# Attention scores from fp32r halves in the two row halves of the array instead of three bf16 parts over its rows

**Profile.** The page is one execution under the profiler, slowest core; times in us unless marked ns, Lnnn a source line. Parts: engine busy times, 40 slices in busy tenths (PEclk is TensorE's granted clock), DMA queues, the critical chain, the costliest instruction groups (busy, mean ns, idle before and its releaser), DMA issues. The chain is left out here.

```text
span 4315.3 us, 82614 instructions
## 1 busy us (share of the span) xinstructions
PE 4105.1 (95%) x23552; PEld 1868.9 (43%) x23552; DVE 3511.1 (81%) x6453; ACT 2585.6 (60%) x3018; POOL 567.8 (13%) x971
## 2 busy tenths in 40 slices
PE   7999994999999999999999999999999999889999
PEld 6778773222222222222222222222222222278888
DVE  6888884988888888888888888888888888367676
ACT  4444441366666666666666666666666666644454
POOL 3666665000000000000000000000000000011111
PEclk9999996799999999999999999999999999999999
DMA  3232325133023030321303023030311000011111
GB/s 100 93 111 97 105 95 108 18 47 44 23 29 44 8 44 5 46 33 16 46 5 44 15 37 44 8 44 5 47 27 22 17 5 15 25 64 63 63 68 40
DMA packets 159829, 190.98 MB, mean 44 GB/s; under 512 B 22305, under 2 KB 122273, under 8 KB 159777
## 3 DMA queue, kind: packets, MB, share of 16 engines
q1 hardware_dynamic: 159776, 190.31, 20.3%
HBM read 113.98 MB, written 75.50 MB: 44 GB/s over the span
## 5 line engine op out<-in xcount | busy, mean ns | idle before, releaser
L1124 DVE TENSOR_REDUCE b_maxes<-b_banks 128x1 f32<-128x512 f32 x4096 | 2557.0, 684 | 424.3 <-PE b_banks L993 409.8
L1097 ACT ACTIVATE b_probs<-b_banks 128x1024 f32<-128x1024 f32 x2048 | 1984.9, 1021 | 1014.9 <-PE b_banks L1049 1014.6
L993 PE MATMUL b_banks<-b_k_stack,b_q_stack 96*128 (+1 forms) x4096 | 1424.5, 387 | 72.9 <-DMA b_k_stack<-qk_dram 40.0
L1049 PE MATMUL b_banks<-b_q_stack,b_k_stack 99*128 (+1 forms) x4096 | 1222.1, 379 | 0.8 <-ACT b_probs L1097 0.2
L1010 PE MATMUL b_banks<-b_probs,b_v 128*32 128x512 f32 x8192 | 1091.7, 605 | 0.6 <-ACT b_probs L1097 0.6
L993 PEld LDWEIGHTS b_banks<-b_k_stack,b_q_stack 96*128 (+1 forms) x4096 | 319.8, 97 | 1258.5 <-DVE b_maxes L1124 690.7
L1049 PEld LDWEIGHTS b_banks<-b_q_stack,b_k_stack 99*128 (+1 forms) x4096 | 398.5, 98 | 491.2 <-ACT b_probs L1097 25.8
L974 POOL TENSOR_TENSOR b_shift_parts<-b_shift,b_one 128x16 bf16<-128x16 f32 x64 | 14.2, 221 | 2881.8 <-DVE b_shift L1127 2881.8
L1010 PEld LDWEIGHTS b_banks<-b_probs,b_v 128*32 128x32 f32 x8192 | 161.2, 108 | 420.2 <-issue 418.2
L192 PE MATMUL a_banks<-w_w_hi,a_hT_hi 128*128 128x256 f32 x512 | 148.0, 289 | 4.4 <-DVE a_hT_lo L320 4.1
L192 PE MATMUL c_banks<-w_w_hi,c_hT_hi 128*128 128x256 f32 x512 | 145.6, 284 | 2.1 <-issue 2.1
(11 more groups left out here) (171 smaller groups left out, 4181.6 us busy)
## 6 DMA issues: line engine op xcount, KB each, us to landing
qk_dram<-a_parts SPq DMA_DIRECT2D x16, 1536.0 KB, 5.9
b_q_stack<-qk_dram SPq DMA_DIRECT2D x96, 256.0 KB, 13.3
b_k_stack<-qk_dram SPq DMA_DIRECT2D x96, 256.0 KB, 15.0
v_dram<-a_v_sb SPq DMA_DIRECT2D x16, 1024.0 KB, 4.3
b_v<-v_dram SPq DMA_DIRECT2D x64, 256.0 KB, 3.2
ctx_dram<-b_ctx_sb SPq DMA_DIRECT2D x64, 256.0 KB, 2.4
c_raw<-ctx_dram SPq DMA_DIRECT2D x16, 1024.0 KB, 5.0
b_q_stack<-b_shift_t SPq DMA_DIRECT2D x768, 1.0 KB
```

The source lines that it names most:

```text
L993: pe.matmul(bank_of(place), q_stack[0:SR, bass.ds(at + (j * SEQ + tile * P), P)], k_stack[0:SR, bass.ds(slot + (j * SEQ + piece * CH), CH) ...
L1049: last = pe.matmul(banks[:, j, :], k_stack[:, bass.ds(kslot + (j * SEQ + kb * P), P)], q_stack[:, bass.ds(qat + j * SEQ, CH)], start=True, ...
L1097: act.activation(probs[:, kb % 2, 2 * half:2 * half + 2, :], banks[:, 2 * half:2 * half + 2, :], ACT.Exp, scale=SCORE_SCALE).then_inc(exp_ ...
L1124: dve.reduce_max(maxes[:, pair, piece:piece + 1], bank_of(place), axis=X).then_inc(freed_s, 1)
```

**Starting point.**

| what | value |
|---|---|
| measured time, median of 3 | 4320.39 us (4318.05 to 4320.8) |
| span of the profiled execution | 4315.3 us |
| TensorE busy (PE) | 4105.1 us, 95% |
| VectorE busy (DVE) | 3511.1 us, 81% |
| ScalarE busy (ACT) | 2585.6 us, 60% |
| GpSimd busy (POOL) | 567.8 us, 13% |
| row maximum reductions, DVE | 4096, 2557.0 us busy |
| exponentials, ACT | 2048, 1984.9 us busy |
| first product of the attention stage | at 750.55 us of the span |

**Reference program.**

```python
q = rope(proj(Wq, bq)); k = rope(proj(Wk, bk)); v = proj(Wv, bv)   # 16 heads of 16
scores = einsum('bhqd,bhkd->bhqk', q, k) * scale
ctx = einsum('bhqk,bhkd->bhqd', softmax(scores), v)
x = x + 0.5 * ffn(layernorm(x))
x = x + attention(layernorm(x))
x = x + 0.5 * ffn(layernorm(x))
```

**Patch.** The projection stage splits q and k into two fp32r halves instead of three bf16 parts, so two operations per tile on ScalarE or GpSimd are gone. Three products of halves are stacked over 48 rows, plus three rows for the maximum. Heads 0 and 2 of a group lie in partitions 0 to 63 and heads 1 and 3 in 64 to 127, so that two score products, or two products for the row maxima, form a pair in different row halves and different banks. A pair for the maxima is issued after one wait, for the later of its two banks. One such pair follows the first score pair of a block, and one follows the value products. The stacks keep two groups of heads instead of three, the loop is unrolled over eight passes, and the rows of the maximum are stored by four transfers per pass instead of twelve.

```diff
 VW = 32
 PARTS = 3
-
-Q_PART = (0, 0, 0, 1, 1, 2)
-K_PART = (0, 1, 2, 0, 1, 0)
-SR = HD * len(Q_PART)
-SHIFT_ROW = SR
+HALVES = 2
+
+Q_HALF = (0, 0, 1)
+K_HALF = (0, 1, 0)
+SR = HD * len(Q_HALF)
 STACK = SR + PARTS
-RING = 3
+ROWS_OF = (0, P // 2)
+PR = QUAD // 2
+RING = 2
...
-            def second_part_late(j, t):
-
-                pool.wait_ge(rest_s, j * TT + t + 1)
-                pool.tensor_tensor(parts[:, 1, :, t * P:(t + 1) * P], rest[:, t % 2, :, :],
-                                   w.consts[:, 3, 0:1].unsqueeze(2).to_broadcast([P, 4, P]), ALU.mult).then_inc(part1_late_s, 1)
...
             def step(i, front=False, back=False, late=False, ahead=False, load=False):
-                if late:
-                    for t in (TT - 2, TT - 1):
-                        second_part_late(i - 2, t)
-                        last_part(i - 2, t)
                 if ahead:
                     norm_root(pool, f, f.ln1, i + 1)
                 if back:
                     for t in range(TT):
                         rope_tile(i - 1, t)
-                        if t >= 2:
-                            last_part(i - 1, t - 2)
...
+            def qk_hi(j, t):
                 act.wait_ge(roped_t_s, j * TT + t + 1)
                 if t == 0:
-                    wait(act, parts_out_s, j * 16)
-                act.activation(parts[:, 0, :, t * P:(t + 1) * P],
-                               f.tr[t % 2].rearrange("p (c n) -> p c n", n=P), ACT.Copy).then_inc(part0_s, 1)
-
-            def second_part(j, t):
-                act.wait_ge(rest_s, j * TT + t + 1)
-                act.activation(parts[:, 1, :, t * P:(t + 1) * P], rest[:, t % 2, :, :], ACT.Copy).then_inc(part1_s, 1)
+                    wait(act, halves_out_s, j * 16)
...
+            def qk_lo(j, t):
+                dve.wait_ge(qk_hi_s, j * TT + t + 1)
+                dve.tensor_tensor(halves_r[:, 1, :, t * P:(t + 1) * P], f.tr[t % 2].rearrange("p (c n) -> p c n", n=P),
+                                  halves[:, 0, :, t * P:(t + 1) * P], ALU.subtract).then_inc(qk_lo_s, 1)
...
-    SLOT = QUAD * SEQ
+    SLOT = PR * SEQ
+    PAIRS = QUAD * TT
+    KP = SEQ // CH
+    PASSES = GROUPS * QC
+    PERIOD = RING * QC
+    NM = 3
+    TURN = 6
+    PLACES = PAIRS * KP + 2
+    AHEAD = 26
+    PER_PASS = PAIRS * KP + 1
+
     ident_b = sb("ident_b", [P, P], BF16)
-    q_stack = sb("q_stack", [STACK, RING * SLOT], BF16)
-    k_stack = sb("k_stack", [STACK, RING * SLOT], BF16)
+    q_stack = sb("q_stack", [P, RING * SLOT], F32R)
+    k_stack = sb("k_stack", [P, RING * SLOT], F32R)
     v_sb = sb("v", [P, KB, QUAD, VW])
...
@@ -873,39 +838,57 @@
     def done(n, place):
         if isinstance(n, int) and n == 0:
-            return place + 1 if place < TURN else place
+            return place if place <= TURN else max(place - 2, TURN)
         if isinstance(n, int) and n == PASSES:
-            return n * NU
-        return n * NU + place
+            return n * PER_PASS - 1 + (1 if place > TURN else 0)
+        return n * PER_PASS - 1 + (place if place <= TURN + 1 else place - 1)
     def bank_free(n, place):
-        first = isinstance(n, int) and n == 0
-        before = [p for p in range(place) if p % NM == place % NM and not (first and p == TURN)]
-        if isinstance(n, int) and n == PASSES:
-            return n * NU - 1
-        if before:
-            return done(n, before[-1])
-        return 0 if first else done(n - 1, max(p for p in range(NU) if p % NM == place % NM))
-
-
-    def slot_of(n):
-        return ((n // QC) % RING) * SLOT
+        if place >= NM:
...
+
+    def run(eng, step):
+
...
+            def load_half(stack, r, which, g, slot):
+                half = (K_HALF if which else Q_HALF)[r]
+                for par in range(2):
+                    rows = (g % QC) * (QUAD * HD) + (half * 2 + which) * D
+                    src = qk_dram[bass.ds(g // QC, 1), bass.ds(rows, QUAD * HD), :].rearrange(
+                        "b (pr par d) t -> par d (b pr) t", par=2, d=HD)[par]
+                    first = ROWS_OF[par] + HD * r
+                    dst = stack[first:first + HD, slot:slot + SLOT].bitcast(F32).rearrange("p (j t) -> p j t", j=PR)
+                    sp.dma_start(dst, src).then_inc(stack_s, 16)
+
+            def load_stacks(g, part):
...
-            def store_rows(n):
-
-                sp.wait_ge(freed_s, done(n + 1, TURN))
-                at = slot_of(n) + (n % QC) * CH
-                for c in range(PARTS):
-                    for j in range(QUAD):
-                        first = c * PAIRS + j * TT
-                        sp.dma_start(q_stack[SHIFT_ROW + c:SHIFT_ROW + c + 1, bass.ds(at + j * SEQ, CH)],
-                                     shift_t[first:first + TT, :]).then_inc(rows_s, 16)
+            def store_rows(n, part):
+
+                sp.wait_ge(freed_s, done(n + 1, TURN + 1))
+                for par in range(2):
+                    for j in range(PR):
+                        first = (par * PR + j) * PARTS * TT
+                        row = ROWS_OF[par] + SR
+                        at = slot_of(part) + j * SEQ + (part % QC) * CH
+                        sp.dma_start(q_stack[row:row + PARTS, at:at + CH].bitcast(F32),
+                                     shift_t[first:first + PARTS * TT, :].bitcast(F32)).then_inc(rows_s, 16)
             def store_ctx(m):
                 sp.wait_ge(ctx_s, m + 1)
...
-            def unit(n, place, slot, at):
-
-                pair, piece = divmod(place - (place > TURN), KP)
-                j, tile = divmod(pair, TT)
-                wait(pe, freed_s, bank_free(n, place))
-                pe.matmul(bank_of(place), q_stack[0:SR, bass.ds(at + (j * SEQ + tile * P), P)],
-                          k_stack[0:SR, bass.ds(slot + (j * SEQ + piece * CH), CH)],
+            def unit(n, part, place):
+
+                pair, par = divmod(place - (2 if place > TURN else 0), 2)
+                j, rest = divmod(pair, TT * KP)
+                tile, piece = divmod(rest, KP)
+                head = slot_of(part) + j * SEQ
+                rows = slice(ROWS_OF[par], ROWS_OF[par] + SR)
+                qat = head + (part % QC) * CH + tile * P
+                kat = head + piece * CH
+                pe.matmul(bank_of(place), q_stack[rows, qat:qat + P], k_stack[rows, kat:kat + CH],
                           start=True, stop=True).then_inc(user_s, 1)
...
                 pe.wait_ge(freed_s, bank_free(n, TURN))
                 pe.transpose(bank_of(TURN)[:, 0:P // 2].bitcast(BF16), shift_parts[:, :], ident_b[:, :]).then_inc(user_s, 1)
+
+            def max_pair(n, part, place):
+
+                if place == 0:
+                    if part % QC == 0:
+                        pe.wait_ge(stack_s, (n // QC + 1) * LOADS)
+                elif place == TURN:
+                    if not (isinstance(n, int) and n == 0):
+                        turn(n)
+                    return
+                wait(pe, freed_s, bank_free(n, place + 1))
+                unit(n, part, place)
+                unit(n, part, place + 1)
             def add_values(m, kb):
@@ -1011,69 +1009,54 @@
                                      start=(kb == 0), stop=(kb == KB - 1))
                 last.then_inc(pv_s, 1)
...
+            def scores(part, kb, j):
+
+                kat = slot_of(part) + j * SEQ + kb * P
+                qat = slot_of(part) + j * SEQ + (part % QC) * CH
+                for par in range(2):
+                    rows = slice(ROWS_OF[par], ROWS_OF[par] + STACK)
+                    last = pe.matmul(banks[:, 2 * j + par, :], k_stack[rows, kat:kat + P], q_stack[rows, qat:qat + CH],
+                                     start=True, stop=True)
+                last.then_inc(score_s, 1)
+
+            def step(m, part):
...
                 todo = []
                 if not (isinstance(m, int) and m + 1 >= PASSES):
-                    todo = places(m + 1, AHEAD, NU) + places(m + 2, 0, AHEAD)
-                if isinstance(m, int) and m == 0:
-                    pe.wait_ge(ones_s, 1)
+                    todo += [(m + 1, part + 1, place) for place in range(AHEAD, PLACES, 2)]
+                if not (isinstance(m, int) and m + 2 >= PASSES):
+                    todo += [(m + 2, part + 2, place) for place in range(0, AHEAD, 2)]
+                elif isinstance(m, int) and m + 2 == PASSES:
+                    todo += [(PASSES, 0, TURN)]
+
+                def users():
+                    if todo:
+                        n, at, place = todo.pop(0)
+                        max_pair(n, at, place)
+                        if place == TURN:
+                            users()
+
                 pe.wait_ge(rows_s, (m + 1) * ROWS)
-                kslot = pe.snap(slot_of(m)) if not isinstance(m, int) else slot_of(m)
-                qat = pe.snap(kslot + (m % QC) * CH) if not isinstance(m, int) else kslot + (m % QC) * CH
-
-                def scores(kb, half):
-
```

(55 more changed lines are left out.)

**Forecast.** Bound: the TensorE-VectorE wait loop, 2.73 to 2.81 us a block. A pass of 16 x 2.75 + 0.4 = 44.4 us instead of 45.3 gives back 60 us, projection perhaps 10: 4,250 us, range 4,110 to 4,410.

**Effect.** Change in run time: +3.1%.

The changed kernel takes 4448.98 us, the median of four runs (4432.06 to 4483.42), against 4319.22 us before: a ratio of 1.031 (95% interval 1.0268 to 1.0352). It is slower by 130 us. The forecast was 4,250 us, between 4,110 and 4,410.

A forecast was written before the change was run, and what follows sets the result against it.

The forecast's parts named there:

- The mechanism: Attention block: a pair waits for both its banks out of three and TensorE issues in order; VectorE idles about 0.3 us.
- row halves run side by side: Attention products: if row halves overlap as column quarters do, TensorE needs about 2.1 us a block.
- VectorE's floor of 2.49 us: Attention block: VectorE's four reductions need 2.49 us and become the floor, which was not expected to be reached.
- the two stretches of the loop: Attention block: 1.57 us from pair A to B, 1.16 (up to 0.08 more) from B to the next A.
- a pair that has to load its weights in the open: Attention products: a pair was taken to cost about one fp32r product, 0.24 us.
- The prediction's own way to slower: Attention pairs: fp32r loads of 0.19 us run one after the other, pair 0.38, block about 3.0, near 4,500 us; slower 0.30.
- 0.62 for faster: Whole kernel: chance 0.62 of being faster, beside 0.08 for within 0.2% and 0.30 for slower.
- The turn of the shifts: Each of 64 attention passes: it holds the next pair until its copy is done, estimated 0.4 us.
- The projection stage gave more than forecast: Projection stage: it loses work on GpSimd and ScalarE, perhaps 10 us of its length.

**Why the prediction was wrong.**

**The main cause.** The kernel was to be 70 us faster and is 130 us slower. It was lost in the attention passes, which make up about 70% of the time and grew by 166 us, while a shorter projection stage gave back 51. Of the 166 us, 79 are there because every plain pass is slower (47.7 us against 46.2 or 46.7), and 87 belong to the turns of the loop, of which more below. The plain passes are paced by a loop between TensorE and VectorE: three banks, filled in one fixed order. It takes 1.28 us from pair B (the maxima products behind the value products) to pair A (those behind the first score pair), through B's load and product, one reduction and the signal back. It takes 1.67 us more from A to the next B, through A itself, the second score pair and the value products. That is 2.95 us a block of 128 keys where TensorE, fully busy, took 2.83 us before. With the second score pair moved out of the 1.67 us, and nothing else changed, a block took 2.71 us and the kernel, its passes written out, 4137.8 us instead of 4367.7. Halving TensorE's eight products to four pairs brought nothing, because TensorE now stands still for a part of this loop: its busy share of the stage fell from 99% to 81%.

**The mechanism was forecast, and the step that failed is the size of its terms.** The prediction said that row halves run side by side, which the trace bears out (two fp32r loads in 0.19 us, two products in 0.50 us). The Trainium skill, "TensorEngine Tiling (Array Packing)", Key Properties, says the same, that different tiles can load and multiply in parallel. The prediction also said that VectorE's floor of 2.49 us would not be reached, and it named the two stretches of the loop. It gave them 1.16 to 1.24 and 1.57 us, 2.73 to 2.81 together, of which it used 2.75, against 1.28 and 1.67 measured. The term that was mis-sized is a pair that has to load its weights in the open, which the prediction priced like one product in a stream, at 0.24 us. A pair right behind another one costs 0.23 us (two score pairs in 0.63 us against one in 0.40). A pair behind a wait or behind the value products costs 0.34 us from its start to the next: its 0.19 us load starts only together with it and not during the products before. That happens once in each stretch, 0.1 us each; for the first of them the prediction had allowed up to 0.08. At 2.75 us a block the change gained 0.08 us on the 2.83 before; at 2.94 it loses 0.11, about 113 us over 1,024 blocks. These 0.19 us a block, 195 us in all, and the 87 us at the turns of the loop are the two large parts of the miss of about 200 us; a shorter projection stage and passes that had been longer before than was counted took some of it back. So the number of the kernel without the loop's turns, 4,367.7 us, lies inside the forecast range, while its direction is still wrong. The prediction's own way to slower, the two halves loading one after the other (3.0 us a block, 4,500 us), did not occur, though its number came near: both loads take 0.19 us together. A margin of 3% was within the error of its terms, and 0.62 for faster was too sure.

**The turn of the loop was put at nothing.** The change unrolls the attention loop over eight passes instead of two. At a turn VectorE stood for 3.97 us with nothing to wait for, TensorE got no products for 3.79 us, and its granted clock then was 0.50 of full, its 1.2 GHz level, for 20 us. Some 75 us later TensorE's own turn left it without a product for 3.4 us, and the clock fell again. This came at each of five turns. In the kernel before a turn cost about 0.5 us (passes of 46.7 and 46.2 us), and the clock stayed at 1.00. With the passes written out the kernel took 4367.7 us, 81 us less than with the loop, and the long passes were gone. That the stop is the fetching of instructions is an inference: the page lists 166 and 132 packets on the two instruction queues against 30 and 23 before, but no run isolated it, and the number of packets alone does not do it: with the passes written out it is 145 and 76, and there is no stop. The Trainium skill, "TensorE: Matmul & The Clock Gate", What's actually happening, says that the half clock is the state after idleness. The trace agrees, at 0.50 after 3.79 us without a product, where it was 1.00.

**The turn of the shifts was counted on one side only.** Once a pass, the transpose of the previous pass's shifts (its row maxima) takes a bank of the ring. The prediction added an estimated 0.4 us a pass for it. One block per pass takes 3.6 us instead of 2.94, so 0.7 us are really there. But the kernel before had two longer blocks in a pass, 3.38 and 3.15 us instead of 2.83, or 0.87 us. The change is no worse in this. A pass before was 46.2 to 46.7 us and not the 45.3 that 16 plain blocks give.

**The start of attention.** The first row maxima stand alone, with no scores between them, and there the clock is at 0.50 in both kernels. Before, one product and one reduction took 0.60 us, at the pace of VectorE. The change issues a pair only when both its banks are free, and two take 1.57 us, with VectorE idle for 0.28 between pairs. From the first product to the first score product it is 69.7 us against 54.6, which makes 15 of the 21 us that this stretch grew.

**The projection stage gave more than forecast,** 51 us and not 10. TensorE has the same work there; what changed is VectorE's speed. VectorE's groups in the same 400 us of that stage, before:

```profile
L382 DVE SCALAR_TENSOR_TENSOR a_y<-a_ffn_out,a_gate_half,a_x_res 128x256 f32<-128x256 f32 x40 | 28.1, 701 | 2.1
...
L211 DVE TENSOR_SCALAR a_x2n<-a_y,a_ln_moments,a_ln_rstd 128x256 f32<-128x256 f32 x36 | 42.1, 1228 | 0.0
```

and after:

```profile
L384 DVE SCALAR_TENSOR_TENSOR a_y<-a_ffn_out,a_gate_half,a_x_res 128x256 f32<-128x256 f32 x42 | 20.5, 489 | 2.2
...
L213 DVE TENSOR_SCALAR a_x2n<-a_y,a_ln_moments,a_ln_rstd 128x256 f32<-128x256 f32 x40 | 13.8, 407 | 0.0
```

The same normalisation took 1,228 ns an operation beside GpSimd's splitting of the second and third bf16 parts, and takes 407 ns without it. In one chunk of the kernel before the four of them lie at 642.36 to 646.55 us, and GpSimd's four operations of the split at 641.85 to 646.40. At four a chunk that is 3.3 us, and 51 us over 16 chunks are 3.2. TensorE had waited for this tile before its transposes, 17.1 us in seven chunks, 2.4 us in each; after the change that wait is gone. The Trainium skill, "GPSIMD Engine Reference", Specifications, says that GpSimd and VectorE share their SBUF interfaces, with contention for some kinds of VectorE instructions. That the normalisation slows beside GpSimd agrees with it, 1,228 ns against 407. But this was read from the two traces and not tried by a run of its own, so this cause is argued and not shown.

**What to carry to other kernels.**

When a ring of buffers joins two engines and one of them issues in a fixed order, add up the round trip before making either engine faster: time from issue to first result, one use, the signal back, and everything that the order puts between. If that sum is near the present pace, a speed-up of one engine brings little and the order of the work is what to change: put work that needs no buffer of the ring into the stretch that waits anyway. Count the first pair after a wait with its load in the open, and look at what a longer unrolled loop body does at its turn before giving it away as free.

**What the hardware showed that was not expected.**

The half clock can outlast by far what brought it on. In the kernel in which each product waited for its own bank, TensorE was at the lower level from 960 to 1000 us and busy without a gap. Windows of that kernel, columns as above:

```profile
960.00:1000.00 40.00, 40.00 (x143) 13.09 (x142) 21.12 (x35) 18.67 (x19) 0.00 (x0) 0.50 0.02 7
1000.00:1040.00 40.00, 39.68 (x150) 12.99 (x146) 23.35 (x39) 18.60 (x19) 1.11 (x5) 0.55 0.09 27
1040.00:1060.00 20.00, 17.76 (x112) 6.42 (x112) 16.99 (x28) 14.79 (x15) 0.00 (x0) 1.00 0.57 80
```

A pass then took 73.6 us instead of 47.1. Later the clock stayed at 0.50 from 2,440 to 3,010 us, through most of eight passes in a row of 73.5 to 75.8 us, with TensorE busy for 568 of these 570 us. What lets the clock up again was not found. In the changed kernel, where the two products start together, the low clock after a stop lasted from about 7 to 48 us. In the kernel before it was at 1.00 from 820 to 3,700 us, through all turns of its loop. Whether pairs in row halves have a part in this, or only the longer gaps, no run separates.
